# A recommendation tower on one core: the 128-wide TensorE products issued as column groups of 32, the mix by whole row tiles, a PSUM bank of its own for the permutation, and another order of calls

**Profiler page.** One profiled execution on the slowest core, in us unless ns is written; L12 is line 12 of the kernel. 1 busy time (PEld: TensorE's weight loads), 2 busy tenths in 40 slices (PEclk: granted clock), 3 DMA queues, 4 the chain that ended last, 5 costly groups with the idle time before them and its releaser, 6 DMA issues.

```text
span 178.9 us, 9422 instructions
## 1 busy us (share of the span) xinstructions
PE 166.7 (93%) x3983; PEld 121.7 (68%) x3983; DVE 130.4 (73%) x352; ACT 114.4 (64%) x423; POOL 102.4 (57%) x108
## 2 busy tenths in 40 slices
PE   6999989999999999999899999999899999998853
PEld 3385554679687867786778696686667767876632
DVE  4758759765688967787978897879856878889321
ACT  3120726555489877868897797777957697877330
POOL 2777777777777777777777777777775000000000
PEclk9999999999999999999999999999999999999995
DMA  4754745621111111111111111111111000000000
GB/s 106 177 141 163 198 93 156 165 47 33 28 33 26 32 27 29 33 28 31 32 23 32 27 34 32 27 28 33 30 28 29 4 4 5 4 4 5 7 0 2
DMA packets 8257, 8.65 MB, mean 48 GB/s; under 512 B 4158, under 2 KB 4984, under 8 KB 8216
## 3 DMA queue, kind: packets, MB, share of 16 engines
q0 software_dynamic: 3328, 3.41, 10.4%
q1 hardware_dynamic: 4743, 4.59, 8.9%
q10 hardware_dynamic: 144, 0.05, 0.1%
HBM read 8.05 MB, written 0.01 MB: 45 GB/s over the span
## 4 chain that ended last, share of the span: by engine, by line
PE 82%; DVE 8%; ACT 6%; issue 3%; ACTq 0%; DVEq 0%
PE pL L589 10%; PE pM L503 10%; PE pA L515 9%; PE pT L488 9%; PE pZ L531 7%; PE pW L608 6%; PE pT L479 4%; PE pW L621 4%; PE pZ L544 4%; PE pM L419 4%; PE pM L425 2%; PE pW L572 2%; PE pL L572 2%; DVE crossed L1524 2%; PE pW L614 2%
## 5 line engine op out<-in xcount | busy, mean ns | idle before, releaser
L366 POOL DMA_INDIRECT emb<-in_tables,rows_sb x104 | 102.2, 982 | 34.4 <-issue 31.4
L971 ACT ACTIVATE embs<-emb,rstd 128x64 f32<-128x64 f32 x104 | 27.7, 340 | 1.8 <-DVE rstd L1477 1.8
L1487 DVE SCALAR_TENSOR_TENSOR y<-pA,gs_sb,shift 128x1024 f32<-128x1024 f32 (+1 forms) x17 | 21.0, 1232 | 3.4 <-PE pA L515 3.3
L952 ACT ACTIVATE embT<-pT 128x256 f32<-128x256 f32 (+1 forms) x32 | 11.0, 344 | 15.6 <-PE pT L479 15.5
L1513 DVE TENSOR_TENSOR tx<-y,rstd 128x512 f32<-128x512 f32 (+1 forms) x34 | 20.8, 654 | 0.1
L488 PE MATMUL pT<-gram,embT 128*128 128x128 f32 x104 | 19.8, 304 | 1.2 <-ACT embT L952 0.8
L1497 DVE TENSOR_REDUCE ss<-sq 128x32 f32<-128x1024 f32 (+1 forms) x17 | 19.5, 1146 | 0.8 <-ACT sq L987 0.5
L1461 DVE TENSOR_TENSOR prod<-pT,emb 128x256 f32<-128x256 f32 (+1 forms) x32 | 12.1, 378 | 10.1 <-PE pT L488 9.9
L515 PE MATMUL pA<-m_sb,ws_sb 64*128 64x512 f32 (+1 forms) x68 | 18.3, 616 | 0.0
L503 PE MATMUL pM<-mix_sb,embs 64*128 64x96 f32 (+3 forms) x260 | 18.1, 278 | 0.0
L987 ACT ACTIVATE sq<-y 128x1024 f32<-128x1024 f32 (+1 forms) x17 | 17.1, 1004 | 0.9 <-DVE y L1487 0.8
(11 more groups left out here) (106 smaller groups left out, 265.4 us busy)
## 6 DMA issues: line engine op xcount, KB each, us to landing
emb<-in_tables,rows_sb POOLq DMA_INDIRECT x104, 2.6
w_sb<-in_w SPq DMA_DIRECT2D x5, 256.0 KB, 3.2
wl_sb<-in_wl SPq DMA_DIRECT2D x4, 256.0 KB, 4.2
dense_sb<-in_dense SPq DMA_DIRECT2D x1, 512.0 KB, 3.8
w_sb<-in_w SPq DMA_DIRECT2D x1, 512.0 KB
fold_sb<-in_fold SPq DMA_DIRECT2D x1, 256.0 KB
wsi_sb<-in_wsi SPq DMA_DIRECT2D x1, 208.0 KB, 2.4
wd_sb<-in_wd SPq DMA_DIRECT2D x1, 128.0 KB, 4.0
```

Of the source, the lines that this page charges most:

```text
L366: pool.indirect_dma_start(emb[:, q, pair, D_SPARSE * half:D_SPARSE * (half + 1)], None, tables[:, :], bass.IndirectOffsetOnAxis(rows_sb[:, ...
L971: a = act.activation(embs[:, q % 2, k, cols], emb[:, q, k, cols], ACT.Copy, scale=rstd1[:, r % 2, at:at + 1])
L1487: dve.scalar_tensor_tensor(y2[:, n % 2, 0:2 * u.size].rearrange("e (h b) c -> e h (b c)", h=2), pA[:, :].rearrange("e (h w) -> e h w", h=2 ...
```

**Starting point.**

| what | value |
|---|---|
| time, median of 3 runs | 180.95 us |
| profiled execution, its own time | 181.73 us |
| span of that execution | 178.9 us |
| TensorE matmul busy (PE) | 166.7 us, 93%, 3983 instructions |
| TensorE weight load busy (PEld) | 121.7 us, 68% |
| VectorE (DVE) | 130.4 us, 73% |
| ScalarE (ACT) | 114.4 us, 64% |
| GpSimd (POOL) | 102.4 us, 57% |
| mean granted TensorE clock | 0.986 of full speed |

**Reference program.**

```python
x = layer_norm(dense_t @ Wd.T, gd, bd)                                  # 512 x 128
y = layer_norm(jnp.einsum('bnd,ed->bne', sparse_t, Ws), gs, bs)         # 26 embeddings of 64 -> 128
y = jnp.einsum('bne,pn->bep', y, Wsi)                                   # 26 -> 32
y = layer_norm(y, gsi, bsi)
T = jnp.concatenate([x[:, None, :], jnp.swapaxes(y, 1, 2)], axis=1)     # 33 vectors of 128
Z = jnp.einsum('bnd,bmd->bnm', T, T)
out = layer_norm(Z[:, TRIL_I, TRIL_J] @ Wl.T, gl, bl) * mask            # 528 pairs -> 512, 384 in use
h = jnp.concatenate([out, dense_t], axis=1)
h = relu(h @ W_top1 + b_top1)                                           # 768 -> 512
h = relu(h @ W_top2 + b_top2)                                           # 512 -> 256
y = h @ W_top3
```

**Change tried.**

`stage_t`, `turn_u` and `turn_h1` no longer use the transpose instruction: each is four ordinary products with the identity, one for each group of 32 columns of the array. `stage_u` and `sum_u` are cut into the same four groups. A tile of the mix now holds 128 consecutive rows (four to six samples) in place of two tiers of 64 rows (three or four samples each), so `stage_m` multiplies all 128 rows at once, in four column groups, into one bank of PSUM; there were 64 rows by 128 columns in two tiers, into two banks. The bank that this frees, `pX`, takes the permutation, which shared `pZ` with the crossing, and some products of the start. `stage_z` therefore no longer waits for the permuted pairs of the part before. `stage_p`, the projection, stays as it was. The lists of calls of TensorE, ScalarE and VectorE are in a new order, with 16 idle products in place of 18. On the host the rows and samples are laid out to match.

```diff
+COLUMN_GROUPS = [slice(P // 4 * c, P // 4 * (c + 1)) for c in range(4)]
...
-        first, last = t * TP // N_SPARSE, (t * TP + TP - 1) // N_SPARSE
+        first, last = t * P // N_SPARSE, (t * P + P - 1) // N_SPARSE
...
-        pM = bank("pM", TIERS)
+        pM = bank("pM")
+        pX = bank("pX")
...
-            return pZ[:, 512 - BLOCK * PERM * PG:512].rearrange("k (b t g) -> k b t g", t=PERM, g=PG)[:, :, lo:hi, :]
+            return pX[:, 0:BLOCK * PERM * PG].rearrange("k (b t g) -> k b t g", t=PERM, g=PG)[:, :, lo:hi, :]
...
 def stage_t(r):
                 for k in range(lo, hi):
-                    mm = pe.transpose(pT[:, P * (k - lo):P * (k - lo + 1)], emb[:, UNITS[n].q, k, :], eye_sb[:, :])
+                    for cols in COLUMN_GROUPS:
+                        mm = pe.matmul(pT[cols, P * (k - lo):P * (k - lo + 1)], emb[:, UNITS[n].q, k, cols], eye_sb[:, :], start=True, stop=True)
...
 def stage_u(r):
                 for k in range(hi - lo):
-                    mm = pe.matmul(pT[:, 2 * P + P * k:2 * P + P * (k + 1)], embT[:, r % 2, P * k:P * (k + 1)],
-                                   gram[:, :], start=True, stop=True)
+                    for c, cols in enumerate(COLUMN_GROUPS):
+                        rows = slice(P * k + P // 4 * c, P * k + P // 4 * (c + 1))
+                        mm = pe.matmul(pT[cols, 2 * P + P * k:2 * P + P * (k + 1)], embT[:, r % 2, rows], gram[:, :],
+                                       start=True, stop=True)
...
 def stage_m(n):
-                    for tier in range(TIERS):
-                        rows = slice(TP * tier, TP * (tier + 1))
-                        at = 512 * tier + PROJ * first
+                    for cols in COLUMN_GROUPS:
                         mm = pe.matmul(
-                            pM[:, at:at + PROJ * count], embs[rows, u.q % 2, t, :],
-                            mix_sb[rows, col:col + count, :].rearrange("p b c -> p (b c)"),
+                            pM[cols, PROJ * first:PROJ * (first + count)], embs[:, u.q % 2, t, cols],
+                            mix_sb[:, col:col + count, :].rearrange("p b c -> p (b c)"),
                             start=t == segments[0][0], stop=t == segments[-1][0], skip_group_check=True)
...
 def stage_z(n):
-                after(pe, pairs_ready, parts_before(n))
...
 def permute(part):
+                after(pe, pairs_ready, part)
...
 def sum_u(r):
-                pe.matmul(pL[:, P:P + 1], same_sb[:, :], uss[:, r:r + 1], start=True, stop=True).then_inc(u_summed, 1)
+                for cols in COLUMN_GROUPS:
+                    mm = pe.matmul(pL[cols, P:P + 1], same_sb[:, cols], uss[:, r:r + 1], start=True, stop=True)
+                mm.then_inc(u_summed, 1)
...
 def turn_u(r):
-                pe.transpose(pW[:, 0:P], u_sb[:, :], eye_sb[:, :]).then_inc(u_turned, 1)
+                for cols in COLUMN_GROUPS:
+                    mm = pe.matmul(pW[cols, 0:P], u_sb[:, cols], eye_sb[:, :], start=True, stop=True)
+                mm.then_inc(u_turned, 1)
...
 def turn_h1(r):
-                pe.transpose(pW[:, 2 * P:3 * P], h1_part[:, :], eye_sb[:, :]).then_inc(h1_turned, 1)
+                for cols in COLUMN_GROUPS:
+                    mm = pe.matmul(pW[cols, 2 * P:3 * P], h1_part[:, cols], eye_sb[:, :], start=True, stop=True)
+                mm.then_inc(h1_turned, 1)
...
 # TensorE's list of calls, a stretch of it
             stage_t(9)
+            link_part(0)
             stage_m(3)
+            stage_u(9)
             turn_u(0)
-            stage_u(9)
-            permute(1)
+            stage_z(2)
             sum_u(0)
             stage_p(3)
+
+            stage_t(10)
+            permute(1)
             top1_part(0)
...
 def copy_m(n):
-                act.activation(m_sb[:, n % 2, 0:w].rearrange("p (i c) -> p i c", i=TIERS),
-                               pM[:, :].rearrange("p (i c) -> p i c", i=TIERS)[:, :, 0:w // TIERS],
-                               ACT.Copy).then_inc(m_ready, 1)
+                act.activation(m_sb[:, n % 2, 0:w], pM[:, 0:w], ACT.Copy).then_inc(m_ready, 1)
```

More of the change, by code:

```diff
@@ L670, in _ @@
             stage_t(5)
-            stage_z(0)
             stage_u(5)
             stage_p(1)
+            stage_z(0)
+            idle_products(2, 1)
+            stage_m(2)
+            stage_t(6)
+            multiply_bl()
+            stage_u(6)
+            stage_p(2)
+            stage_t(7)
+            multiply_dense(0)
             permute(0)
[L675 to L679, removed]
+            stage_u(7)
             multiply_dense(1)
-            stage_u(6)
@@ L700, in _ @@
             sum_u(0)
             stage_p(3)
+            stage_t(10)
+            permute(1)
             top1_part(0)
-            stage_t(10)
-            stage_z(2)
             stage_u(10)
+            stage_m(4)
             turn_h1(0)
+            stage_t(11)
             link_part(1)
-            stage_t(11)
+            stage_p(4)
+            stage_u(11)
+            sum_u(1)
             top2_part(0)
+            stage_z(3)
+            turn_u(1)
+            stage_t(12)
             permute(2)
-            sum_u(1)
@@ L714, in _ @@
[L714 to L721, removed]
             top1_part(1)
             stage_u(12)
+            link_part(2)
             turn_h1(1)
+            stage_t(13)
+            permute(3)
+            stage_m(5)
             sum_u(2)
-            stage_t(13)
+            stage_u(13)
             top2_part(1)
-            stage_u(13)
-            permute(3)
+            link_part(3)
@@ L731, in _ @@
             turn_u(2)
[L732 to L735, removed]
             stage_p(5)
             stage_t(14)
+            top1_part(2)
+            stage_u(14)
+            stage_m(6)
+            turn_h1(2)
+            stage_t(15)
             stage_z(4)
-            stage_u(14)
             top2_part(2)
-            stage_t(15)
-            stage_m(6)
+            stage_u(15)
+            stage_p(6)
+            sum_u(3)
             turn_u(3)
-            sum_u(3)
@@ L747, in _ @@
-            stage_u(15)
             permute(4)
             top1_part(3)
+            stage_t(16)
             link_part(4)
-            stage_t(16)
+            stage_z(5)
+            stage_u(16)
             turn_h1(3)
-            stage_p(6)
+            stage_m(7)
             top2_part(3)
+            permute(5)
             sum_u(4)
-            stage_u(16)
-            stage_z(5)
-            stage_m(7)
+            stage_t(17)
+            stage_p(7)
             turn_u(4)
-            stage_t(17)
+            stage_u(17)
@@ L763, in _ @@
+            stage_z(6)
             top1_part(4)
-            stage_u(17)
-            permute(5)
+            link_part(5)
+            stage_t(18)
+            permute(6)
             turn_h1(4)
-            stage_p(7)
-            link_part(5)
+            stage_u(18)
+            sum_u(5)
             top2_part(4)
[L771 to L774, removed]
             stage_t(19)
             turn_u(5)
-            permute(6)
+            stage_m(8)
@@ L810, in _ @@
             stage_t(23)
+            top1_part(7)
             permute(8)
+            sum_u(7)
             stage_u(23)
-            top1_part(7)
             stage_p(10)
+            stage_z(9)
             link_part(8)
+            stage_t(24)
             turn_h1(7)
-            stage_z(9)
-            stage_t(24)
+            stage_m(11)
+            stage_u(24)
             top2_part(7)
-            stage_m(11)
             sum_u(8)
+            permute(9)
             turn_u(8)
-            stage_u(24)
             stage_p(11)
-            permute(9)
             top1_part(8)
+            stage_t(25)
+            stage_z(10)
+            turn_h1(8)
+            stage_u(25)
             link_part(9)
-            stage_t(25)
-            turn_h1(8)
             top2_part(8)
-            stage_u(25)
+            permute(10)
+            sum_u(9)
+            stage_t(26)
             turn_u(9)
-            sum_u(9)
-            stage_z(10)
+            stage_u(26)
+            stage_m(12)
+            stage_t(27)
             top1_part(9)
-            stage_t(26)
-            permute(10)
+            stage_u(27)
+            stage_z(11)
             turn_h1(9)
-            stage_m(12)
-            stage_u(26)
-            stage_z(11)
             stage_p(12)
-            stage_t(27)
             link_part(10)
             top2_part(9)
+            stage_t(28)
+            stage_m(13)
+            turn_u(10)
+            stage_u(28)
+            sum_u(10)
             permute(11)
[L851 to L855, removed]
+            stage_p(13)
             top1_part(10)
-            stage_u(28)
-            stage_m(13)
+            stage_t(29)
             link_part(11)
             turn_h1(10)
-            stage_p(13)
             stage_z(12)
-            stage_t(29)
+            stage_u(29)
             top2_part(10)
             sum_u(11)
-            stage_u(29)
+            stage_t(30)
```

(350 more changed lines are left out.)

252 lines of the change are left out of this document (102 added, 150 removed).

**Effect.** Change in run time: +10.3%.

The changed kernel takes 200.57 us (median of 4 runs, 198.22 to 202.44) against 180.81 us before (four runs): 1.103 times as long, 95% interval 1.090 to 1.116. It is 20 us slower. The longest of the four runs after, 202.44 us, counts as a slow one and is left out of the ratio. The profiled execution took 201.0 us, with a span of 199.1 us.

The account below looks back on a forecast made before the run. The prediction took TensorE to bound the kernel nearly everywhere after the start; cheaper Gram products, sums, turns and fewer idle products, less dearer transposes and mix, summed to near 4 us saved: 177.2 us, 80% range 173.0 to 181.8 us.

Parts of the forecast that it names:

- the price of a column-grouped product: Link part: five 128x128x128 products in 40 instructions take 1.23 us, 0.246 us each; used to price the newly cut products.
- The forecast saving on TensorE: All changed TensorE products and turns together, with two idle products fewer: near 4 us less on TensorE.
- The Gram products: Gram products of 52 tile pairs: from 0.32 us each to the link's 0.246 us, 3.8 us less in all.
- The transposes: Transposes of 52 tile pairs, now full products: from 0.185 us each to the link's price, 3.2 us more in all.
- The 32 turns: The 32 turns on TensorE: from 0.31 us each to some 0.26 us, 1.5 us less.
- the sums: Sums over one column, 5.2 us for 16 calls: half with narrow, overlapping weights, 2.5 us less.
- the mix: Mix, same 65 segments but wider: a four-segment unit about 1.1 us against 1.04, 1 us more in all.
- the bank for the permutation and the new order: Crossing's wait removed, costing little; order may shorten or lengthen fill and tail by a microsecond; nothing added.
- The prediction's way to slower: Transposes and mix cost 4.2 us, sums and turns give nothing, order opens 3 us of waits: 184 us; slower chance 0.12.

**Why the prediction was wrong.**

The prediction was 177.2 us, because TensorE would do about 4 us less work; the kernel takes 200.57 us.

**The main cause.** TensorE ran out of instructions. The change cuts products into four column groups, and each group brings its own matmuls and weight loads: 5,235 pairs of matmul and weight load in place of 3,983, fetched in 41 packets of 16 KB in place of 31. In the trace after the change TensorE stands still 24 times, 0.3 to 2.0 us each and 19.1 us in all, at steps of about 126 matmuls, which is one packet, or a multiple of that. Every stop ends 1.22 to 1.51 us after a packet has landed, often in the middle of a run of products behind one and the same wait. Before the change there is no such stop. 19.1 us of stops and 0.9 us more busy time account for 20.0 of the 20.2 us by which the span grew.

**How the runs show it.** With the transposes, Gram products, turns and sums back at full width, but the new order, the new bank and the wider mix kept, the kernel took 181.26 us, 1.003 times the time before. With these column groups put into the old kernel, in the old order, it took 188.59 us (187.13 us in the profiled run, with 6.1 us of stops), while TensorE was busy for 166.3 us, no longer than before. With only the mix at full width it took 189.0 us, although TensorE was then busy for longer (168.7 us). With only the transposes and turns put back it took 181.23 us: 5.9 us of stops were left, and TensorE was busy for 5.4 us less than in the changed kernel. Nine of the stops in the changed kernel, 8.2 us, come after the last gather of GpSimd, so the traffic of the gathers is not needed for them. So neither the order nor the price of the products made the main part of the loss; the supply of instructions did.

**The step that failed.** The prediction took the price of a column-grouped product, 0.246 us, from the link part, where such products already stood, and multiplied it by the number of products. That treated the supply of instructions as free at any rate: the sum has no term for it, and it cost 19.1 us. After 50 us, the starts of two packets are at least 3.44 us apart in the changed kernel and 3.60 us before, and 20 of 35 intervals are under 4.0 us, against 6 of 27 before. The parts of one such cycle can be read at the stops: the next packet begins 1.0 to 2.7 us after TensorE resumes, takes 1.15 us in the mean, and TensorE resumes 1.4 us after it: about 3.6 us where the first part is shortest. So in this trace one packet is fetched ahead, while TensorE works through the one before. Before the change, 126 matmuls were 5.3 us of TensorE's busy time on the average (166.7 us for 3,983), longer than such a cycle; after it they are 4.0 us (167.6 us for 5,235), about the median time between two packets, 3.95 us. A packet whose matmuls take less than that leaves TensorE without work.

The count in a single stretch does not tell this. Two dense stretches of the kernel before ran without a stop, and a stretch after the change has no more matmuls than the first of them, but has stops (busy time of each engine with counts, then clock, DMA share and GB/s; two of before, then one of after):

```profile
100.00:110.00 10.00, 10.00 (x331) 8.03 (x331) 9.02 (x26) 8.69 (x36) 7.57 (x8) 1.00 0.16 30
159.00:169.00 10.00, 8.68 (x376) 6.95 (x380) 6.97 (x22) 5.98 (x26) 0.00 (x0) 1.00 0.02 4
```

```profile
120.00:130.00 10.00, 8.18 (x331) 6.05 (x322) 6.46 (x22) 6.90 (x27) 7.69 (x8) 1.00 0.17 29
```

In the second stretch of before the packets began 3.6 to 3.7 us apart, at the pace of the stops after; there the old kernel had little room left.

The Trainium skill, on its page "Runtime: NRT & Kernel Launch", section "Instruction fetch mechanics", says that instructions come in blocks of 16 KiB, 256 instructions each, and that crossing a block's boundary is mostly hidden. The packets here have that size. Before the change no stop shows, so the hiding holds there; in the changed kernel it does not, since the boundaries cost 19.1 us.

**The forecast saving on TensorE was not there either.** The Gram products did get cheaper, 0.44 us in place of 0.64 us for two on the chain, more than forecast. The transposes got dearer by the same 0.20 us, 0.57 in place of 0.37, where 0.12 was forecast: a transpose was one instruction pair and became eight. The 32 turns, forecast to save 1.5 us, rose from 10.1 to 14.9 us of busy time; the sums fell from 5.2 to 4.4 us, where half was forecast, and the mix rose from 18.1 to 20.9 us, where 1 us was, although a unit of it takes 1.03 us on the chain where it took 1.04. (The prediction called a segment of the mix half a product; by the count of its instructions, eight, it is a whole one, and the same price then gives 1.15 us for a unit, not 1.1.) Busy times of lines overlap, so these do not add up to a time; the union of all of them stayed, 166.7 against 167.6 us.

**What was right.** TensorE does bound the kernel, and the bank for the permutation and the new order were together worth next to nothing: kept with the wider mix, and with the other products back at full width, they gave 181.26 us. The prediction's way to slower, 184 us, had dearer transposes and a dearer mix, which came, and 3 us of new waits; but it looked for these between the engines, and they came from the instruction queue, six times as long.

**What stays open.** The loss is not in proportion to the count: with only the transposes and turns put back (4,647 pairs) the time was 181.23 us, with 4,845 to 4,979 pairs 187 to 191, with 5,235 197 to 202. The traces give a likely reason for the large last step. Counted on from the stops at about 126 matmuls a packet, TensorE began 35 of 37 packets of the changed kernel within 1.1 to 1.6 us of their landing, with or without a visible gap, but only 24 of 35 where the column groups stood alone in the old order. So in the changed kernel hardly any packet came early enough to hide a further instruction; this was read, not tested, and no run with a count in between was made. The runs at 187 to 191 us were on another chip than one of the two series at 197 to 202 (that of the other is not known); the kernel before took 180.77 us on the one and 181.02 us on the other. That only one packet is fetched ahead is read from the traces; no run varied it.

**What to carry to other kernels.**

Before a product is cut into smaller tiles on a TensorE that is already full, count its instructions: compare TensorE's busy time for one packet of them (here 126 matmul and weight-load pairs) with the time from one packet of the instruction queue to the next when the queue is kept busy (in the changed kernel 3.4 us at the least, 3.95 us in the median). At 5.3 us of work per packet there was no stop, at 4.0 us there were 19.1 us of stops. A gap that ends on "issue" in the middle of a call, at equal steps of instructions, is a fetch that came late; here both orders of calls had such gaps. Cut only what gains by it: here two transpose instructions of 0.37 us became sixteen matmuls of 0.57 us.

**What the runs showed of the hardware.**

- TensorE's instructions come in packets of 16 KB, one for 126 pairs of matmul and weight load. A packet takes 1.15 us in the mean, and TensorE, when it had run dry, went on 1.22 to 1.51 us after its end. The next packet began 1.0 to 2.7 us after TensorE went on, so one was fetched ahead.
- On such narrow products TensorE can use instructions faster than they arrive: stops of up to 2.0 us, 19.1 us in all at 41 packets in 199.1 us, none over 0.15 us at 31 packets in 178.9 us. The shortest time between two packets after 50 us was 3.44 us in the one trace and 3.60 us in the other.
- A stop shows as "issue" in the waits. The chain of waits had 15% of it, and the busy time of TensorE hardly moved.
